# First expert's rows in four transfers, VectorE's normalising by halves of one expert ahead, and one signal per row tile

## The edit

The load of the first expert is made in four transfers, one per row tile, each with its own semaphore. VectorE starts with the first expert only, tile by tile as they land; then, for each half of the current expert, it first normalises the same half of the next expert and then finishes the current half (`slots_out`). Each of the two gated sums of a half signals GpSimd, which waits for each tile. The signals on `y_chain` count six per expert where they counted four.

```diff
+        first_landed = [sem(f"first_landed{t}") for t in range(GT)]
...
-            for e in range(E):
+            for t in range(GT):
+                sp.dma_start(g_rows[:, 0, t], slots_v[0, :, t]).then_inc(first_landed[t], 16)
+            for e in range(1, E):
                 if e >= GR:
-                    sp.wait_ge(y_chain, 4 * (e - GR + 1))
+                    sp.wait_ge(y_chain, 6 * (e - GR + 1))
                 sp.dma_start(g_rows[:, e % GR], slots_v[e]).then_inc(g_landed[e], 16)
...
                 for t in range(GT):
-                    if t % 2 == 0:
-                        pool.wait_ge(y_chain, 4 * e + 2 * (t // 2 + 1))
+                    pool.wait_ge(y_chain, 6 * e + 3 * (t // 2) + t % 2 + 2)
                     g.indirect_dma_start(out_rows, ...)
...
-            def slots_normed(e):
-                dve.wait_ge(g_landed[e], 16)
+            def slots_normed(e, r):
+                if e and r == 0:
+                    dve.wait_ge(g_landed[e], 16)
                 if e >= 2:
-                    dve.wait_ge(gT_made, 2 * (e - 1))
-                for t in range(GT):
+                    dve.wait_ge(gT_made, 2 * (e - 2) + r + 1)
+                for t in (2 * r, 2 * r + 1):
+                    if e == 0:
+                        dve.wait_ge(first_landed[t], 16)
                     v.tensor_scalar(g_n[:, e % 2, t], ...).then_inc(gn_ready, 1)
 
-            slots_normed(0)
-            slots_normed(1)
+            def slots_out(e, r):
+                c = 6 * e + 3 * r
+                dve.wait_ge(y_made, 2 * e + r + 1)
+                if c:
+                    dve.wait_ge(y_chain, c)
+                v.tensor_tensor(g_y[:, :, :], g_bank(e, r)..., be_sb[:, e]..., ALU.add).then_inc(y_chain, 1)
+                dve.wait_ge(y_chain, c + 1)
+                for q in range(2):
+                    t = 2 * r + q
+                    v.scalar_tensor_tensor(out=g_out[:, e % 2, t], ...).then_inc(y_chain, 1)
+
+            slots_normed(0, 0)
+            slots_normed(0, 1)
             for e in range(E):
-                if e + 2 < E:
-                    slots_normed(e + 2)
-                if e >= 2:
-                    dve.wait_ge(y_out[e % 2], 16 * GT * (e // 2))
                 v.tensor_copy(g_tok[:, e], g_rows[:, e % GR, :, TOK])
                 for r in range(2):
-                    ... (bias add, then two gated sums, of which the second signals)
+                    if e + 1 < E:
+                        slots_normed(e + 1, r)
+                    if e >= 2 and r == 0:
+                        dve.wait_ge(y_out[e % 2], 16 * GT * (e // 2))
+                    slots_out(e, r)
...
                     if e >= 2:
-                        pe.wait_ge(y_chain, 4 * (e - 2) + 2 * r + 1)
+                        pe.wait_ge(y_chain, 6 * (e - 2) + 3 * r + 1)
```

More of the change, by code:

```diff
@@ L939, in slots_normed @@
                     v.tensor_scalar(g_n[:, e % 2, t], g_rows[:, e % GR, t, 0:D], g_rows[:, e % GR, t, MEAN:MEAN + 1],
                                     g_rows[:, e % GR, t, RSTD:RSTD + 1], ALU.subtract, ALU.mult).then_inc(gn_ready, 1)
-            slots_normed(0)
-            slots_normed(1)
+            def slots_out(e, r):
[3 more added lines that the diff above has]
+                    dve.wait_ge(y_chain, c)
+                v.tensor_tensor(g_y[:, :, :], g_bank(e, r)[:, :].rearrange("p (q n) -> p q n", q=2),
+                                be_sb[:, e].rearrange("p (o n) -> p o n", o=1).to_broadcast([P, 2, D]),
+                                ALU.add).then_inc(y_chain, 1)
+                dve.wait_ge(y_chain, c + 1)
+                for q in range(2):
+                    t = 2 * r + q
+                    v.scalar_tensor_tensor(out=g_out[:, e % 2, t], in0=g_y[:, q], scalar=g_rows[:, e % GR, t, GATE:GATE + 1],
+                                           in1=g_rows[:, e % GR, t, 0:D], op0=ALU.mult, op1=ALU.add).then_inc(y_chain, 1)
```

## The computation

```python
x = x + _L0_xattn_ref(_layernorm(x), ctx_1024, ctx_1024, mask, Wq, bq, Wk, bk, Wv, bv, Wo, bo)
x = x + _L0_ffn_ref(_layernorm(x), wg, W, b)

def _L0_ffn_ref(x, wg, W, b):                 # T = 4096 tokens, E = 8, capacity C = 512
    probs = softmax(xt @ wg); idx = argmax(probs)
    mask = one_hot(idx, E); locations = cumsum(mask) - mask
    mask = mask * (locations < C)
    gate = sum(probs * mask)
    exp_in = einsum('tec,th->ech', dispatch, xt)
    exp_out = einsum('ech,efh->ecf', exp_in, W) + b[:, None, :]
    out = einsum('tec,ecf->tf', combine, exp_out)
```

## Baseline

| | |
|---|---|
| time, median of 3 | 469.59 us (469.56 to 470.0) |
| profiled execution: time, span | 470.42 us, 468.7 us |
| busy over the span | PE 406.5, DVE 356.3, POOL 286.2, ACT 280.3 us |
| stretch from 370 us on: DVE g_y (L954) | 11.0 us in 16, mean 690 ns |
| the same: DVE g_tok (L949) | 1.4 us in 8 |
| the same: ACT copies to g_T (L728) | 9.6 us in 16, mean 599 ns |
| the same: PE expert products (L1212) | 32.0 us in 128, mean 397 ns |
| the same: PE transposes of slots (L1198) | 10.8 us in 64, mean 300 ns |
| mean granted TensorE clock | 0.929 |

### Its profile

The page is one execution under the profiler, slowest core; times in us unless marked ns, Lnnn a source line. Parts: engine busy times, 40 slices in busy tenths (PEclk is TensorE's granted clock), DMA queues, the critical chain, the costliest instruction groups (busy, mean ns, idle before and its releaser), DMA issues.

```text
span 468.7 us, 12248 instructions
## 1 busy us (share of the span) xinstructions
PE 406.5 (87%) x3588; PEld 299.8 (64%) x3588; DVE 356.3 (76%) x937; ACT 280.3 (60%) x565; POOL 286.2 (61%) x487
## 2 busy tenths in 40 slices
PE   0568889999999999999999999999999995179940
PEld 0453656777677777768676777677766655168830
DVE  6318757878988898888989878989788755259860
ACT  2441767777877778687868677777777671022200
POOL 3666637565677676777767677677662543407773
PEclk9965989999999999999999999999999997569985
DMA  6577672635344453636362634445362321185221
GB/s 201 171 243 252 224 197 73 174 82 151 103 150 117 140 142 120 173 104 190 88 192 68 183 87 142 116 135 136 116 170 83 115 71 43 29 266 171 98 100 56
DMA packets 59787, 64.10 MB, mean 137 GB/s; under 512 B 6532, under 2 KB 56678, under 8 KB 59619
## 3 DMA queue, kind: packets, MB, share of 16 engines
q1 hardware_dynamic: 54690, 51.01, 38.3%
q0 software_dynamic: 4224, 12.08, 7.0%
q10 hardware_dynamic: 832, 0.53, 0.4%
HBM read 21.59 MB, written 16.93 MB: 82 GB/s over the span
## 4 chain that ended last, share of the span: by engine, by line
PE 76%; DVE 9%; DMA 5%; issue 4%; POOL 3%; ACT 2%; POOLq 0%; DVEq 0%; SPq 0%
PE bank L993 20%; PE bank L1040 15%; PE bank L1010 13%; PE bank L1024 12%; PE bank L984 8%; PE bank L1118 3%; DVE g_y L954 2%; DMA out<-ks,g_tok 2%; DVE ks L960 1%; DMA qs<-nm_rows 1%; POOL out L574 1%; PE bank L1212 1%; PE bank L1051 1%; DVE mx L767 1%; DVE ks L939 1%
## 5 line engine op out<-in xcount | busy, mean ns | idle before, releaser
L767 DVE TENSOR_REDUCE mx<-bank 128x2 f32<-128x512 f32 x256 | 165.7, 685 | 35.0 <-PE bank L1024 32.9
L597 ACT ACTIVATE probs<-bank 128x512 f32<-128x512 f32 x256 | 139.0, 595 | 56.3 <-PE bank L1010 54.6
L1024 PE MATMUL bank<-ks,qs 99*128 99x256 bf16 x512 | 101.3, 281 | 1.1 <-DVE mx L767 1.1
L1010 PE MATMUL bank<-qs,ks 102*128 102x256 bf16 x512 | 98.3, 275 | 1.8 <-DMA qs<-nm_rows 1.7
L1040 PE MATMUL bank<-probs,v_sb 128*32 128x256 f32 x1024 | 82.1, 393 | 0.0
L474 POOL TENSOR_TENSOR qk<-qk,parts 128x512 f32<-128x512 f32 x32 | 37.4, 1170 | 47.4 <-ACT parts L643 42.7
L1010 PEld LDWEIGHTS bank<-qs,ks 102*128 102x128 bf16 x512 | 40.9, 100 | 34.6 <-issue 22.2
L1024 PEld LDWEIGHTS bank<-ks,qs 99*128 99x128 bf16 x512 | 48.6, 99 | 18.2 <-issue 6.0
L574 POOL DMA_INDIRECT out<-ks,g_tok x32 | 32.3, 1008 | 23.3 <-DVE ks L960 14.1
L540 POOL DMA_INDIRECT slots_d<-rows,sloti x32 | 33.0, 1032 | 13.8 <-issue 7.2
L633 ACT ACTIVATE qk<-bank,bias_qk 128x256 f32<-128x256 f32 x64 | 26.9, 471 | 24.3 <-PE bank L993 24.3
(11 more groups left out here) (108 smaller groups left out, 738.7 us busy)
## 6 DMA issues: line engine op xcount, KB each, us to landing
ks<-parts SPq DMA_DIRECT2D x96, 128.0 KB, 2.4
qs<-parts SPq DMA_DIRECT2D x96, 128.0 KB
slots_d<-weT POOLq DMA_DIRECT2D x8, 520.0 KB, 5.4
g_rows<-slots_d SPq DMA_DIRECT2D x8, 520.0 KB, 5.3
x_sb<-in_x SPq DMA_DIRECT2D x16, 256.0 KB, 3.9
c_sb<-in_ctx SPq DMA_DIRECT2D x16, 256.0 KB, 3.6
xr<-in_x SPq DMA_DIRECT2D x16, 256.0 KB, 2.9
out<-rows SPq DMA_DIRECT2D x16, 256.0 KB, 3.7
```

Of the source, the lines that this page charges most:

```text
L597: a.activation(probs[:, n % 4], P2[n % 2][:, :], ACT.Exp, scale=SCALE).then_inc(exp_done, 1)
L767: v.tensor_reduce(mx[:, h // HH, :, h % HH], P1[h % 2][:, :].rearrange("p (q t) -> p q t", q=TC), AX.X, ALU.max, negate=True).then_inc(max ...
L1010: r = t_.matmul(P2[n % 2][:, j * S:(j + 1) * S], ks[0:KROWS, slot, h, c * P:(c + 1) * P], qs[0:KROWS, slot, h, :], start=True, stop=True)
L1024: r = t_.matmul(P1[h % 2][:, q * S:(q + 1) * S], qs[0:XROW, s, h, q * P:(q + 1) * P], ks[0:XROW, s, h, :], start=True, stop=True)
```

## Measured

The edit hardly moved the run time (-0.26%).

The kernel after takes 468.47 us (median of 20, 466.28 to 469.29) beside 469.61 us of the kernel before on the same chip: ratio 0.9974, 95% interval 0.9962 to 0.9985, which is 0.7 to 1.8 us faster.

What follows compares the result with a forecast made beforehand. The prediction took GpSimd's output scatters to bound the last 60 us, so an earlier first scatter moves the end. Minus 1.2 us (transfers) and minus 0.45 us (signal) gave 469.6 - 1.65 = 468.0 us, range 467.0 to 469.2.

Steps and rivals of the forecast that it cites:

- GpSimd bounds the stretch, and only what lies ahead of the first scatter counts: Last 60 us: GpSimd's 32 output scatters set the pace; moving the first moves the end, later changes count only if one starves.
- The 41.4 us that were forecast for this: First output scatter to the last one's issue: 32.3 us of scatters, 7.6 us fixed gaps, 1.5 us more between them.
- would keep GpSimd (5.1 us) fed: VectorE's token casts, 4.7 us per expert, against 5.1 us for GpSimd's four scatters: GpSimd stays fed, narrowly.
- the feared starving of the third scatter: Output scatters: VectorE's longer rounds starve the third, some 2 us come back, time 470.0 us; no separate chance given.
- The four transfers, minus 1.2 us: First expert's load: first tile at 2.7 us, normalising and transposing overlap arrival, product waits less for the second half; minus 1.2 us.
- The order itself gives nothing: VectorE's reordering of normalising, gated sums and bias adds: adds no work, GpSimd stays fed, so no gain from order itself.
- The signal per tile, minus 0.45 us: Ahead of the first output scatter: it waits for one gated sum rather than two, minus 0.45 us.
- The clock: named as a risk: TensorE's clock rises one product later: some 2 us come back, time 470.0 us; no separate chance given.

## Afterwards

### Why the prediction was right, and in which steps it was not

**The main cause.** The change makes the kernel 1.14 us faster (469.61 to 468.47 us, ratio 0.9974, 0.9962 to 0.9985) because the first output scatter starts earlier, and this takes two parts of it together: the four transfers start the first expert product 1.2 us earlier, and the new order keeps VectorE free for that product's result. With one transfer put back the kernel took 469.51 us, with the old order put back 470.12 us; only with both, 468.47 us. The forecast was 468.0 us, from 467.0 to 469.2.

**GpSimd bounds the stretch, and only what lies ahead of the first scatter counts: right for these two kernels.** From the start of the first scatter to that of the last the traces show 40.73 us before and 40.66 us after, and 7.2 us from there to the end in both. (The 41.4 us that were forecast for this are a sum that contains the last scatter too.) The forecast that VectorE (4.7 us per expert) would keep GpSimd (5.1 us) fed held, and the feared starving of the third scatter didn't come: it started 0.3 us after the second had ended.

**The four transfers, minus 1.2 us: right, and by the mechanism that was given.** The first tile was normalised from 2.16 us after the issue (estimated 2.7), the last from 4.07 us (said to be near the old 3.87), and the product started 5.02 us after the issue instead of 6.20: minus 1.18 us. The Trainium skill, DMA: Bandwidth & Descriptors, in the part on the two cost components, has a fixed cost of about 2.0 us for a DMA plus bytes over 436 GB/s, fitted for transfers issued from GpSimd; by it 130 KB would be an estimated 2.3 us and 520 KB 3.2 us. The trace, with SyncE's queue, agrees on the small transfer (median 2.3 us to landing) and differs on the large one, which took 3.87 us with the next loads issued right behind it; the measurement decides.

**"The order itself gives nothing": true in the kernel before, wrong in this change, and it is the step that failed.** It compared VectorE's work per expert with GpSimd's, an average in steady state, and left out where VectorE stands when the first product ends. Before, its twelve normalisations were over at 416.41 us, 1.8 us ahead of the product's end, so the old order cost nothing, and the new order alone gives nothing (469.62 beside 469.68 us). The four transfers upset this twice: the product ends earlier, and the loads behind it start later, since SyncE needs 0.34 to 0.43 us for each of the four issues (the load of the second expert was issued 1.8 us after the first issue, and 0.4 us after it before). With the old order and the four transfers VectorE sat waiting for the third expert's rows when the product was done, and began the bias add 2.1 us after the product's end. The order is worth 1.65 us there (470.12 against 468.47 us), more than the whole gain of 1.14. The forecast time didn't suffer, and that was luck: the change brought the new order along, without which the minus 1.2 us of the transfers wouldn't have reached the end.

**The signal per tile, minus 0.45 us: right on the path, not seen in the time.** The first scatter follows the product by 2.19 us instead of 2.58, minus 0.39 us. But with one signal per half put back the kernel took 468.41 us, and of the two kernels with one transfer and the new order the one with the signal per tile took 469.51 us, the one without it 469.62. The traces show where it goes: with the new order, first and last scatter lie 40.2 and 40.3 us apart in the two kernels with one signal per half, and 40.7 to 41.0 us in the four with one per tile. With the old order it is 40.7 us before and 40.6 with the signal per tile. So the new order could have shortened this stretch by 0.4 us, and the signal per tile took that back: no scatter starved, but single scatters were longer. Beside the kernel before, the trace of the kernel after keeps its 0.39 us and has the same distance. The two terms, 1.18 and 0.39 us, come to 1.57 us where 1.65 were forecast; the measured 1.14 us, with an interval from 0.7 to 1.8, can't tell a sum of 1.6 from one of 1.2.

**The clock: named as a risk, and its rise varies from trace to trace.** The first product took 3.78 us before and 3.08 after. In five other traces it took 3.78, 3.39, 2.89, 3.24 and 3.35 us, and 2.70 in the kernel whose only change was the order. The product takes 1.89 us at full clock. Two of these kernels gave TensorE filler work (transposes of the identity) while it waited. In the others it had waited 8 to 10 us for the first expert, the clock was at 0.5 (1.2 GHz), and it rose within the product or shortly after its end: before, between 418 and 419 us, with the product over at 418.2; after, at 415, within it. Three traces, all with one transfer, have products that started alike, 6.1 to 6.2 us after the load's issue; they took 3.78, 3.78 and 2.70 us. The Trainium skill, TensorE: Matmul & The Clock Gate, in the part on the clock gate, says that the point of the rise varies from run to run because the gate's counting doesn't start anew with the kernel; these traces agree that it varies. The two profiled spans differ by 3.0 us: 0.67 us had arisen ahead of the load in untouched code, 0.70 us are this clock, and the remaining 1.6 us are the 1.18 and 0.39 us from above.

**What stays open.** What the first product would be worth at full clock, since in both kernels with filler work the clock had fallen again by then, and why single scatters are longer with the signal per tile.

### What to carry to other kernels

Where an earlier start is forecast, look up what the consumer engine is doing at the new time, in its program order, with the new landing times: work ahead that was free while the result was late becomes the bound as soon as it is early. Splitting the first load makes the loads behind it later by the issue time of each piece, so look for who waits on those. A signal that lets the first item of a stream start earlier can go with a longer stream behind it, so measure the stream's length too (here 40.2 to 41.0 us from the first scatter to the last). And where medians differ by about 1 us, compare distances within the traces from a common event; the two profiled spans here differed by 1.9 us more than the medians.

### What the runs showed of the hardware that was not expected

In a kernel that gave TensorE 28 and then 12 transposes of 128x128 to do while it waited for the first expert, TensorE's clock rose to full while it ran nothing else (0.50 from 403 to 405 us, 0.66 from 405 to 407, 1.00 from 407 on). In the kernel after, without them, it was 0.50 from 403 to 415 us. The Trainium skill, TensorE: Matmul & The Clock Gate, in the part on the transpose, says that the full clock does not engage for the transpose mode; these rows differ, and the measurement decides. The clock also fell again: with TensorE busy 1.35 and 1.01 us in the two stretches of 2 us before, the clock was 0.55 in the next, in which it was busy throughout. In both kernels with filler work it had risen early and had fallen again by the product.

The issue of one hardware-queue transfer held SyncE's queue for 0.34 to 0.43 us, and four of them took 1.76 to 1.77 us, in every kernel with four transfers.
